# A graph layer and an expert layer in one kernel: TensorE's expert offsets in registers of their own, one wait at the tile boundary

**Profiler page.** The page is one execution under the profiler, slowest core; times in us unless marked ns, Lnnn a source line. Parts: engine busy times, 40 slices in busy tenths (PEclk is TensorE's granted clock), DMA queues, the critical chain, the costliest instruction groups (busy, mean ns, idle before and its releaser), DMA issues. The chain is left out here.

```text
span 1062.9 us, 21367 instructions
## 1 busy us (share of the span) xinstructions
PE 837.1 (79%) x5567; PEld 563.9 (53%) x5567; DVE 696.0 (65%) x1849; ACT 395.3 (37%) x988; POOL 529.3 (50%) x555
## 2 busy tenths in 40 slices
PE   5999986766766666767666674845999999999995
PEld 2544444543434433444434442834777777777773
DVE  4886935766766666677666566785666666666663
ACT  4444431111212121222110000655666666666663
POOL 2200006777777777777777774001444444444442
PEclk9999998986676787666777777556999999999998
DMA  7754454455545555455553334720323323323331
GB/s 220 262 201 186 178 187 131 146 146 145 153 144 148 152 148 153 144 156 153 147 150 114 108 104 134 242 78 27 47 48 53 51 46 52 53 43 52 53 48 21
DMA packets 71835, 128.15 MB, mean 121 GB/s; under 512 B 14262, under 2 KB 46798, under 8 KB 71598
## 3 DMA queue, kind: packets, MB, share of 16 engines
q0 software_dynamic: 29520, 66.19, 26.3%
q1 hardware_dynamic: 27534, 42.96, 11.7%
q10 hardware_dynamic: 14672, 17.63, 5.3%
HBM read 86.80 MB, written 39.94 MB: 119 GB/s over the span
## 5 line engine op out<-in xcount | busy, mean ns | idle before, releaser
L783 POOL DMA_INDIRECT gathered<-y_table,pair_table x391 | 370.8, 948 | 247.5 <-POOLq L231 128.6
L838 PE MATMUL p_sum<-gathered,hot_w 128*128 x830 | 319.3, 533 | 155.4 <-SPq L774 148.1
L838 PEld LDWEIGHTS p_sum<-gathered,hot_w 128*128 128x128 f32 x830 | 194.9, 259 | 275.5 <-issue 248.0
L862 DVE TENSOR_TENSOR acc<-p_sum,acc 128x256 f32 x415 | 175.7, 423 | 165.9 <-PE p_sum L838 159.0
L1339 PE MATMUL p_h<-xe_h,w1h 128*128 128x128 f16 x896 | 175.4, 220 | 3.2 <-DVE xe_l L1397 3.2
L1339 PE MATMUL p_h<-xe_l,w1h 128*128 128x128 f16 x896 | 175.2, 220 | 0.0
L1339 PE MATMUL p_h<-xe_h,w1l 128*128 128x128 f16 x896 | 175.1, 220 | 0.0
L1350 PE MATMUL p_y<-w,h_h 128*128 x448 | 170.0, 380 | 1.5 <-DVE h_l L1419 1.1
L1276 POOL DMA_INDIRECT out<-y,slot_add x56 | 88.9, 1588 | 160.2 <-PE p_x L1326 135.3
L1301 ACT ACTIVATE h<-p_h,params 128x128 f32<-128x128 f32 x448 | 127.9, 368 | 108.3 <-PE p_h L1339 107.5
L848 DVE TENSOR_SCALAR hot_w<-iota_row,pair_table 128x128 f32<-128x128 f32 x415 | 150.9, 365 | 2.8 <-PEq L231 2.8
(11 more groups left out here) (237 smaller groups left out, 937.4 us busy)
## 6 DMA issues: line engine op xcount, KB each, us to landing
y_table<-ystage SPq DMA_DIRECT2D x48, 512.0 KB, 2.6
x_first<-in_L_ffn_W ACTq DMA_DIRECT2D x64, 256.0 KB, 3.0
gathered<-y_table,pair_table POOLq DMA_INDIRECT x391, 2.8
out<-acc SPq DMA_DIRECT2D x5, 640.0 KB
xn_table<-xn SPq DMA_DIRECT2D x5, 640.0 KB, 3.9
wg<-in_L_gnn_W SPq DMA_DIRECT2D x8, 256.0 KB, 6.2
x_in<-in_x SPq DMA_DIRECT2D x3, 640.0 KB, 4.7
w1h<-in_x SPq DMA_DIRECT2D x1, 1280.0 KB
```

The costliest lines, as they stand in the source:

```text
L783: pool.indirect_dma_start(out=gathered[:, (t + 1) % RING, :], out_offset=None, in_=y_table[:, :], in_offset=bass.IndirectOffsetOnAxis(ap=r ...
L838: pe.matmul(p_sum[p % SUMS][:, 0:D], hot_w[:, p % HOTS, :], gathered[:, ds(need[p % UNROLL] % RING, 1), :].rearrange("p a d -> p (a d)"), ...
L862: V.tensor_tensor(here, p_sum[p % SUMS][:, 0:D], here, ALU.add).then_inc(added, 1)
```

**Timings so far.**

| | us |
|---|---|
| time, median of 3 runs | 1063.89 (1063.82 to 1066.54) |
| the profiled execution | 1064.64 |
| its span in the profile | 1062.9 |

**Computes.**

```python
def reference(x, src, dst, edge_type_8, ...):             # x: 3125 x 256, float32
    x = x + gnn(layernorm(x), ...)                        # 50,000 edges of 8 types
    x = x + ffn(layernorm(x)[None], ...)[0]
    return x

def ffn(x, Wr, br, ln_g, ln_b, W1, b1, W2, b2):           # D = 256, E = 8 experts, H = 1024
    probs = softmax(xt @ Wr + br)
    top_p, top_idx = top_k(probs, 2)
    weights = top_p / top_p.sum(axis=-1, keepdims=True)
    xn = (xt - mu) * rsqrt(var + LN_EPS)
    xe = xn[None] * ln_g[:, None, :] + ln_b[:, None, :]
    h = gelu(einsum('end,edh->enh', xe, W1) + b1[:, None, :])
    y = einsum('enh,ehd->end', h, W2) + b2[:, None, :]
    return (weights[:, :, None] * take_along_axis(...y..., top_idx)).sum(axis=1)
```

**Change tried.** TensorE's program in the slot stage. The expert's two weight offsets were expressions of a register that holds the expert's number; now two pairs of registers hold the offsets of even and odd tiles themselves, and explicit register instructions write them at chunk 5 of the tile before. At the boundary of a tile TensorE waited for `xe_ready`, for `gelu_done` (ahead of chunk 0's `up`) and, behind the six matmuls of that `up`, for `h_ready` and `y_part`; now it waits once, for `h_ready`, ahead of the first `up`.

```diff
--- before.py
+++ after.py
@@ -1326,27 +1326,34 @@
                                 mm = pe.transpose(p_x[:, c * P:(c + 1) * P], rows[:, par, c * P:(c + 1) * P], ident[:])
                             mm.then_inc(turned, 1)
 
-                    def up(s, par, expert, hc):
+                    w1_at = [pe.alloc_register(f"w1_at{k}") for k in range(2)]
+                    w2_at = [pe.alloc_register(f"w2_at{k}") for k in range(2)]
+
+                    def find_expert(packs, s):
+
+                        if exists(s):
+                            shift = BITS * (s % PACK)
+                            pe.reg_alu(w1_at[s % 2], packs[s // PACK], shift, ALU.arith_shift_right)
+                            pe.reg_alu(w1_at[s % 2], w1_at[s % 2], NX - 1, ALU.bitwise_and)
+                            pe.reg_alu(w2_at[s % 2], w1_at[s % 2], HC * 2 * D, ALU.mult)
+                            pe.reg_alu(w1_at[s % 2], w1_at[s % 2], KC * H, ALU.mult)
+
+                    def up(s, par, w1_now, hc):
 
                         k, q = divmod(hc, HALF)
-                        if hc == 0:
-                            wait_from_first(pe, gelu_done, 2 * s - 1)
                         if hc == HALF:
                             wait_from_first(pe, h_ready, 2 * s)
                         for c in range(KC):
-                            at = ds(expert * (KC * H) + (c * H + hc * P), P)
+                            at = ds(w1_now + (c * H + hc * P), P)
                             for n, (wp, xp) in enumerate(((w1h_f, xe_h), (w1h_f, xe_l), (w1l_f, xe_h))):
                                 mm = pe.matmul(p_h[k][:, q * P:(q + 1) * P], wp[:, at], xp[:, par, c, :],
                                                start=(c + n == 0), stop=(c == KC - 1 and n == 2))
                         if q == HALF - 1:
                             mm.then_inc(hidden_made, 1)
 
-                    def down(s, par, expert, hc):
-
-                        if hc == 0:
-                            pe.wait_ge(h_ready, 2 * s + 1)
-                            wait_from_first(pe, y_part, s - 1)
-                        at = expert * (HC * 2 * D) + hc * 2 * D
+                    def down(s, par, w2_now, hc):
+
+                        at = w2_now + hc * 2 * D
                         pe.matmul(p_y[par][:, 0:2 * D], h_h[:, par, hc * P:(hc + 1) * P], w2_f[:, ds(at, 2 * D)],
                                   start=(hc == 0), stop=False)
                         mm = pe.matmul(p_y[par][:, 0:D], h_l[:, par, hc * P:(hc + 1) * P], w2_f[:, ds(at, D)],
@@ -1354,29 +1361,35 @@
                         if hc == HC - 1:
                             mm.then_inc(y_made, 1)
 
-                    def tick(s, half, par, before, expert):
-                        pe.wait_ge(xe_ready, s + 1)
+                    def tick(s, half, par):
+                        w1_now = pe.snap(w1_at[par], min_val=0, max_val=(NX - 1) * KC * H)
+                        w2_now = pe.snap(w2_at[1 - par], min_val=0, max_val=(NX - 1) * HC * 2 * D) if s > 0 else None
+                        if s == 0:
+                            pe.wait_ge(xe_ready, 1)
+                        else:
+
+                            pe.wait_ge(h_ready, 2 * s - 1)
                         for hc in range(HC):
                             if hc == HALF // 2:
                                 turn(s + 1, half + par, 1 - par)
-                            up(s, par, expert, hc)
+                            up(s, par, w1_now, hc)
+                            if s > 0:
+                                down(s - 1, 1 - par, w2_now, hc)
                             if hc == HC - 3:
-                                after = expert_at(pe, packs, s + 1)
-                            if exists(s - 1):
-                                down(s - 1, 1 - par, before, hc)
-                        return after
+                                find_expert(packs, s + 1)
 
                     pe.wait_ge(packs_ready, 1)
                     packs = packs_of(ENG.PE)
-                    before, expert = None, expert_at(pe, packs, 0)
+                    find_expert(packs, 0)
                     turn(0, 0, 0)
                     for s in range(ST):
-                        after = tick(s, s // 2, s % 2, before, expert)
-                        before, expert = expert, after
+                        tick(s, s // 2, s % 2)
+                    w2_last = pe.snap(w2_at[(ST - 1) % 2], min_val=0, max_val=(NX - 1) * HC * 2 * D)
+                    pe.wait_ge(h_ready, 2 * ST - 1)
                     for hc in range(HC):
                         if hc == HALF:
                             pe.wait_ge(h_ready, 2 * ST)
-                        down(ST - 1, (ST - 1) % 2, before, hc)
+                        down(ST - 1, (ST - 1) % 2, w2_last, hc)
 
                 @block.vector
                 def _(dve):
```

**Predicted.** TensorE was taken to bound the slot stage; 0.22 us or a little more in place of 0.13 us, 0.1 us at each of 55 boundaries, made it 5.5 us slower: 1069.5 us, 8 times in 10 within 1057 to 1078.

**After the run.** Slower: a run takes 1.7% more time than it did.

The kernel after takes 1082.78 us, median of 4 runs (1081.76 to 1083.11), beside 1063.86 us of the kernel before in the same runs: a ratio of 1.0169, 95% interval 1.0156 to 1.0182. It is 18.9 us slower. The profiled execution took 1081.76 us, with a span of 1079.9 us.

What follows compares the result with a forecast made beforehand.

Steps and rivals of the forecast that it cites:

- TensorE bounds the slot stage: Slot stage, 56 tiles at about 5.65 us: TensorE runs through each tile and loses time only at the boundary.
- The wait on `h_ready` moves ahead of `up(0)`: Tile boundary: the wait moves from behind `up(0)`'s six matmuls to ahead of them; the stall returns at each boundary.
- The stall: Tile boundary: `up(0)` starts 0.22 us late or more, in place of the present 0.13 us gap.
- The second term: Tile boundary: from the end of `h_l` to the weight load that it releases, 0.13 us.
- The first: Tile boundary: `h_l` ends at 855.26, 0.09 us too late for `up(0)`, which starts at 855.17.
- `down(0)` follows without a gap of its own: Tile boundary, after the late `up(0)`: `down(0)` loses no further time.
- The gap before `down(0)` in the kernel before: Tile boundary: 0.13 us; removing met waits and register arithmetic gives back at most this, 7 us over 55 boundaries.
- The strongest way to the other side: Boundary gap is sequencer work, new restart needs almost none: most of 7 us back, about 1058 us; faster, chance 0.24.
- The first half: Tile boundary: the present gap is the sequencer's work behind the wait.
- the second: Tile boundary: the new restart needs almost none of the sequencer's work, so most of the 7 us come back.

**Why the direction was right and the size wrong.**

The main cause of the 18.9 us is the place of one wait. The kernel after lets TensorE wait for `h_ready` ahead of the first six matmuls of a slot tile instead of behind them, and the `h_l` that raises it ends 0.16 us after those matmuls are due. TensorE then stands 0.30 us, in the mean, at each of 55 boundaries. Two runs show it from both sides. With the four waits put back where they were and the new registers kept, the kernel took 1068.6 us. With the wait left in its new place, and the `h_l` made 0.40 us earlier (by a gelu in two instructions in place of four, which gives half of those chunks another chunk's bias), it took 1066.2 us. The wait moved alone, with the old registers, gave 1093.7 us.

Point by point:

- TensorE bounds the slot stage: right, at a granted clock of 1.00. A tile took 5.66 us before, 5.50 of them matmuls that follow each other without a gap. But its register instructions, which work out the weights' addresses, need nearly as long: five to a chunk, 0.60 us beside the chunk's 0.66 (852.63 to 853.23 in the kernel before), and nine register and semaphore instructions at the boundary, 1.01 us (854.64 to 855.65).
- The wait on `h_ready` moves ahead of `up(0)`, and `h_l` comes too late for it at every boundary, since it follows TensorE's own `up(3)`: right. Before, `up(0)` started on time; after, it starts 0.301 us late in the mean.
- The stall was put at 0.22 us, from an `h_l` 0.09 us late and 0.13 us from its end to the weight load. The second term is right: 0.139 us in the mean, to the first matmul. The first was read from a single tile, which happened to be among the earliest: over 52 boundaries of the kernel before, `h_l` ends 0.16 us late in the mean, between 0.08 and 0.44. All of them were in the trace before the change. The stall so measured 0.301 us; this term is worth 0.08 us a tile, 4.4 us.
- "`down(0)` follows without a gap of its own": this is the step that failed. After the stall the six matmuls of `up(0)` take 0.162 us more than 0.33. So the 0.143 us gap of before, which the prediction let the stall replace, was not taken away: a loss of its size stands beside the stall. This is 0.162 times 55, 8.9 us of the 13.4 that were missing. The traces show why. The wait holds TensorE's register instructions as well (the one that carries it starts 0.04 us after `h_l` ends, 0.65 us behind the one ahead of it), so after it none have run ahead: from the one that carries the wait to the one with the address of `down(0)` they take 0.49 us in the mean, and 0.49 us is what the six matmuls between take in place of 0.33.
- The gap before `down(0)` in the kernel before, 0.143 us, was taken for time that the change could give back at most. Its size was right. It was not a wait for `h_l`: with `h_l` 0.31 us earlier the kernel before took 1064.2 us, beside 1064.3. It is the register and semaphore instructions of the boundary: `down(0)` loads its weights 0.096 us behind the register instruction with its address at all 53 boundaries, and 0.25 to 0.36 us behind it, in the mean, at chunks 2 to 7.
- The strongest way to the other side had the gap as the sequencer's work, that is, register and semaphore instructions, and a restart that needs almost none. The first half is what these records show; the second does not hold. Even with the stall gone, the kernel after took 1066.2 us, for the stretch of `up(0)` was 0.086 us in place of 0.145, and another 0.084 us was lost right behind the new register instructions.

In sum, 0.301 + 0.162 - 0.143 is 0.32 us a boundary, 17.6 us of the 18.9; the prediction had 0.22 - 0.13, rounded up to 0.1, and 5.5 us. The direction was not luck, since the stall that it rests on is there at every boundary, but by the prediction's own terms it hung on 0.09 us, less than the term that it left out.

The registers have two sides. With the waits in their old place they cost 4.3 us (1068.6 beside 1064.3). With the wait ahead of `up(0)` they save some 10 us (29.3 us slower without them, 18.9 with them), since two register instructions no longer stand behind the wait: `up(0)` starts 0.14 us after `h_l` instead of 0.33.

The two losses that the earlier `h_l` leaves in the kernel after, 0.086 us at `up(0)` and 0.084 us behind chunk 5, are together 0.17 us, much like the 0.162 us at `up(0)` in the kernel after itself. That fits one cause, register instructions that TensorE catches up with in one place or the other; the weight load of chunk 6's `down` comes 0.10 us behind its register instruction with the earlier `h_l`, and 0.18 us without. What stays open is how much of the tile's time would go with fewer of these instructions: no run takes any out. Nor do the start times at the tile boundaries say where the last 1.1 us of the 18.9 are.

**What to carry to other kernels.**

When several waits are merged into the one that implies them all, the merged wait stands where the earliest of them stood but is met as late as the latest: ask at what time the strongest one is met, against the first instruction that it now holds. Read that margin at many boundaries, not at one, when it is of the size of the effect (here 0.08 to 0.44 us). Count what else the wait holds: here the register instructions behind it, whose head start was lost with every stall. And do not let a stall cancel an existing gap unless the same cause makes both: shift the cause, as with the earlier `h_l` here, and see whether the gap moves.

**What the hardware showed beyond that.**

- From the end of `h_l` on VectorE to the first matmul that it releases on TensorE it is 0.13 to 0.14 us at all 53 boundaries of the kernel after; with two more register instructions between the wait and the matmul it is 0.33 in the mean.
- A register instruction on TensorE starts 0.10 to 0.15 us behind the one ahead of it (the medians of its kinds, without those that carry a wait that holds), and the weight load of a `down` starts no sooner than 0.09 us behind the one with its address.
- A group of six 128-column matmuls that takes 0.33 us within the tile takes 0.47 right after a stall (855.78 to 856.25), as long as the register instructions for it and for the next `down` (855.69 to 856.15). Behind it chunk 1 loses 0.014 us in the mean and the later ones nothing.
- The Trainium skill, Perfetto Trace Analysis, section Per-engine timelines, says that the end of a TensorE record is estimated, not observed. No run here shows the estimate itself. What the trace shows is that the records overlap: a 128-column matmul is on record for 0.22 us, and the next starts 0.06 us after it. So matmuls count as busy for 48.96 of 50 us in a kernel that starts the first one of a tile 0.30 us late in every 5.94 us. Stalls of this size are seen in start times, not in the busy share.
